# Query, key and value products from the pixels through merged matrices, with positions added to the pixels on VectorE

**Trace summary.** The page is one execution under the profiler, slowest core; times in us unless marked ns, Lnnn a source line. Parts: engine busy times, 40 slices in busy tenths (PEclk is TensorE's granted clock), DMA queues, the critical chain, the costliest instruction groups (busy, mean ns, idle before and its releaser), DMA issues. The chain is left out here.

```text
span 1381.2 us, 33034 instructions
## 1 busy us (share of the span) xinstructions
PE 1295.1 (94%) x8946; PEld 1188.9 (86%) x8947; DVE 1184.9 (86%) x3453; ACT 641.1 (46%) x1275; POOL 806.0 (58%) x811
## 2 busy tenths in 40 slices
PE   7799999999999999999999996889999989999995
PEld 6688888888888888888888886889999989999994
DVE  3589999998999989989999898988888878888885
ACT  2122323213223232132231325768877778888882
POOL 1235666656656667566665664655555546665565
PEclk9899999999999999999999999999999999999998
DMA  8501221211212112112121125889999878778872
GB/s 299 180 32 48 73 71 55 88 47 64 79 47 80 63 60 83 47 72 71 52 87 52 63 78 193 282 292 324 334 322 320 297 242 253 249 236 245 246 242 97
DMA packets 84857, 209.34 MB, mean 152 GB/s; under 512 B 15872, under 2 KB 25376, under 8 KB 84256
## 3 DMA queue, kind: packets, MB, share of 16 engines
q1 hardware_dynamic: 58624, 135.20, 31.0%
q0 software_dynamic: 26176, 73.47, 14.1%
HBM read 97.42 MB, written 84.90 MB: 132 GB/s over the span
## 5 line engine op out<-in xcount | busy, mean ns | idle before, releaser
L1407 POOL DMA_INDIRECT records<-rec,place_of x256 | 267.3, 1044 | 130.0 <-issue 67.9
L1646 PE MATMUL pair<-x_hi,w_sb 128*128 128x256 f32 x1152 | 227.7, 290 | 9.3 <-DMA w_sb<-every 8.4
L1667 PE MATMUL pair<-every,g_hi 128*128 x1152 | 223.3, 287 | 9.0 <-DVE raw L1796 6.0
L785 ACT ACTIVATE kt_sb<-pair,key_scale 128x256 f32<-128x256 f32 x128 | 50.1, 474 | 377.0 <-PE pair L551 377.0
L1839 POOL DMA_INDIRECT partial<-raw,row_of x144 | 142.3, 988 | 110.0 <-DVE raw L1796 74.2
L1646 PEld LDWEIGHTS pair<-x_hi,w_sb 128*128 128x128 f32 x1152 | 186.9, 194 | 12.1 <-DMA w_sb<-every 5.4
L1839 POOL DMA_INDIRECT out<-raw,row_of x144 | 144.2, 1002 | 90.2 <-DVE raw L1796 46.0
L1667 PEld LDWEIGHTS pair<-every,g_hi 128*128 128x128 f32 x1152 | 186.9, 194 | 11.2 <-issue 11.0
L1667 PE MATMUL pair<-every,g_lo 128*128 x576 | 164.4, 285 | 0.0
L1646 PE MATMUL pair<-x_lo,w_sb 128*128 128x256 f32 x576 | 164.2, 285 | 0.0
L1709 ACT ACTIVATE pair<-pair,b_sb 128x256 f32<-128x256 f32 x288 | 118.7, 448 | 60.8 <-PE pair L1646 38.4
(11 more groups left out here) (205 smaller groups left out, 3262.6 us busy)
## 6 DMA issues: line engine op xcount, KB each, us to landing
x_in<-records SPq DMA_DIRECT2D x144, 272.0 KB
w_sb<-every SPq DMA_DIRECT2D x72, 512.0 KB
raw<-partial SPq DMA_DIRECT2D x72, 256.0 KB
x_sb<-x_fm SPq DMA_DIRECT2D x32, 512.0 KB, 3.6
records<-rec,place_of POOLq DMA_INDIRECT x258, 2.4
raw<-w SPq DMA_DIRECT2D x16, 256.0 KB, 5.0
records<-pads SPq DMA_DIRECT2D x2, 1904.0 KB
records<-pads SPq DMA_DIRECT2D x14, 272.0 KB
```

The lines of the kernel that those rows point to most:

```text
L1407: pool.indirect_dma_start(records, bass.IndirectOffsetOnAxis(ap=place_of[:, j, n, c:c + 1], axis=0), rec[:, j, c, :], None).then_inc(scatt ...
L1646: mm = pe.matmul(hidden(j)[:, f, rows], w[:, h, k, f * P:(f + 1) * P], x[:, o, k, rows], start=(n == 0), stop=(n == 3 * KC - 1))
L1667: mm = pe.matmul(dst, x[:, o, k, c * P:(c + 1) * P], w, start=(n == 0), stop=(n == 3 * KC - 1))
```

**Timings so far.**

| | before |
|---|---|
| time, median of 3 runs | 1384.72 us (1381.55 to 1387.57) |
| the profiled execution's own time | 1383.03 us |
| its span in the trace | 1381.2 us |
| mean granted TensorE clock | 0.984 |
| TensorE busy | 1295.1 us (94%) |
| VectorE busy | 1184.9 us (86%) |
| ScalarE busy | 641.1 us (46%) |
| GpSimd busy | 806.0 us (58%) |

**Task.**

```python
restored = patches(x) + positions                 # 16 images x 1024 x 256
h = restored @ dense_w + dense_b                  # the tokens
h = concat([cls_tok, h], axis=1)
n = layernorm(h)
Q, K, V = rope(n @ W_Q), rope(n @ W_K), n @ W_V
h = h + (einsum('bqd,bkd->bqk', Q, K) * decay_mask) @ V
h = h + moe(layernorm(h), router_w, w1, b1, w2, b2)   # softmax, top 2 of 8 experts
```

**Modification.** The layer norm's mean is taken out of the dense matrix ahead of time. The centred dense matrix is then multiplied with the query, key and value matrices during setup, and keys, values and queries are made from the pixels with these merged matrices. The dense product h0 stays, for the residual and the moments. VectorE adds the positions to the pixels in place, between the second and third state step, where the low part of a was made before; the addition to h0 now adds only the bias. The bias of keys and queries enters as a per-partition operand of the rotary products, which become eight instructions instead of four; that of values enters as a product over two rows. The split pixels have two buffers instead of one. The transposes of h0 and both halves of a are gone from the turn.

```diff
 def project(i, j):                                  # TensorE
-    x = [... for half in (x_hi, x_lo)]
+    x = [... for half in (x_hi[j], x_lo[j])]
...
-def transpose_a(i, j):
-    wait(pe, h1_done, 2 * both(i, j, -2))
-    pe.wait_ge(h0_done, 2 * own(i, j))
-    for k in range(KC):
-        for c in range(TILES):
-            mm = pe.transpose(pair[3][:, k, c * P:(c + 1) * P], h0[:, j, c, k * P:(k + 1) * P], ident_sb[:, :])
-        mm.then_inc(at_mm, 1)
...
 def features(i, j, m):
-    x = (lambda k: a_hi[:, k, :]), (lambda k: a_lo[:, k, :])
+    x = (lambda k: x_hi[j][:, k, :]), (lambda k: x_lo[j][:, k, :])
...
-            pe.wait_ge(a_hi_done, 2 * both(i, j))
...
-    low_ready = (lambda: pe.wait_ge(a_lo_done, 2 * both(i, j))) if m == 1 and f == 0 else None
-    split_product(dst[:, f, :], x, w, False, low_ready).then_inc(done, 1)
+    split_product(dst[:, f, :], x, w, False).then_inc(done, 1)
...
 def values(i, j):
-    x = [... for half in (a_hi, a_lo)]
-    mm = split_product(own_bank(pair[2], pair[3], c), x, w, True)
+    x = [... for half in (x_hi[j], x_lo[j])]
+    dst = own_bank(pair[2], pair[3], c)
+    pe.matmul(dst, ones_row[0:2, :], bias_pair[0:2, :], start=True, stop=False)
+    mm = split_product(dst, x, w, True, begin=False)
...
-def position(part, dst):                            # TensorE, setup, twice
-    for c in range(TILES):
-        at = (part * TILES + c) * P
-        for k in range(KC):
-            mm = pe.matmul(own_bank(*dst, c), pos_sb[:, k, at:at + P], dense_sb[:, k, :], ...)
...
+def merge(dst, weight):                             # TensorE, setup, for query and key, then for value
+    for k in range(KC):
+        for j in range(KC):
+            mm = pe.matmul(dst(k), dense_t[:, j, k * P:(k + 1) * P], weight(j), start=(j == 0), stop=(j == KC - 1))
+    mm.then_inc(merged_mm, 1)
...
 def high_x(i, j):                                   # ScalarE
-    act.wait_ge(x_loaded, 16 * own(i, j))
-    wait(act, h0_mm, 2 * own(i, j, -1))
-    wait(act, x_lo_done, own(i, j, -1))
-    act.activation(x_hi[:, :, :], x_sb[:, :, :], ACT.Copy).then_inc(x_hi_done, 1)
+    act.wait_ge(x_summed, own(i, j))
+    wait(act, q_mm, 2 * own(i, j, -2))
+    act.activation(x_hi[j][:, :, :], x_sb[:, :, :], ACT.Copy).then_inc(x_hi_done, 1)
...
-def split_a(i, j):
-    wait(act, q_mm, 2 * own(i, j, -1))
-    copy_banks(lambda m: a_hi[:, m, :], pair[3], at_mm, 2 * both(i, j, -1), a_hi_done)
...
-def add_position(i, j):                             # VectorE
+def take_h0(i, j):
     wait(dve, h1_done, 2 * both(i, j, -2))
     for m, buf in enumerate((pair[0], pair[2])):
         dve.wait_ge(h0_mm, 2 * own(i, j, -1) + m + 1)
-        at = j * TILES + 2 * m
-        dve.tensor_tensor(h0[:, j, 2 * m:2 * m + 2, :], buf[:, :, 0:DX], posw[:, at:at + 2, :], ALU.add)
+        dve.tensor_tensor(h0[:, j, 2 * m:2 * m + 2, :], buf[:, :, 0:DX],
+                          bias_sb[:, :].unsqueeze(1).to_broadcast([P, 2, DX]), ALU.add).then_inc(h0_done, 1)
+
+def add_position(i, j):
+    dve.wait_ge(x_loaded, 16 * own(i, j))
+    dve.tensor_tensor(x_sb[:, :, :], x_sb[:, :, :], pos_sb[:, :, j * W:(j + 1) * W], ALU.add).then_inc(x_summed, 1)
...
-def low_a(i, j):
-    wait(dve, q_mm, 2 * own(i, j, -1))
-    for m in range(2):
-        dve.wait_ge(a_hi_done, 2 * both(i, j, -1) + m + 1)
-        dve.tensor_tensor(a_lo[:, m, :], pair[3][:, m, :], a_hi[:, m, :].bitcast(F32), ALU.subtract)
...
 def rotate(i, j, m):
     for dst, table in ((by_cos, tables), (by_sin, tables + 1)):
-        ins = dve.tensor_tensor(dst[:, m, :, :], src[:, :, :],
-                                rope_sb[:, table, j:j + 1, :].to_broadcast([P, 2, W]), ALU.mult)
+        for f in range(KC):
+            ins = dve.scalar_tensor_tensor(dst[:, m, f, :], src[:, f, :], qk_bias[:, 1 - m, f:f + 1],
+                                           rope_sb[:, table, j, :], ALU.add, ALU.mult)
     ins.then_inc(rope_mult, 1)
...
 def turn(i, j):                                     # VectorE
...
     if lives(i, j, 1):
-        add_position(image(i, j, 1), parity(j, 1))
+        take_h0(image(i, j, 1), parity(j, 1))
...
     if lives(i, j, 0):
         states(i, j, state_tiles(j)[:2])
-    if lives(i, j, 1):
-        low_a(image(i, j, 1), parity(j, 1))
+    if lives(i, j, 2):
+        add_position(image(i, j, 2), j)
     if lives(i, j, 0):
         states(i, j, state_tiles(j)[2:])
```

More of the change, by code:

```diff
@@ L161, in phase1 @@
         x_sb = sb("x_sb", [P, KC, W])
-        x_hi = sb("pixels_hi", [P, KC, W], F32R)
-        x_lo = sb("pixels_lo", [P, KC, W], F32R)
+        x_hi, x_lo = [None, None], [None, None]
+        x_hi[0] = sb("pixels_hi0", [P, KC, W], F32R)
+        x_lo[0] = sb("pixels_lo0", [P, KC, W], F32R)
         dense_hi = sb("dense_hi", [P, KC, DX], F32R)
         dense_lo = sb("dense_lo", [P, KC, DX], F32R)
-        posw = sb("posw", [P, S // P, DX])
+        pos_sb = sb("pos_sb", [P, KC, S])
+        sb("pixels_end", [P, 64])
         qkv_hi = sb("qkv_hi", [P, QKV], F32R)
         qkv_lo = sb("qkv_lo", [P, QKV], F32R)
-        a_hi = sb("a_hi", [P, KC, W], F32R)
-        a_lo = sb("a_lo", [P, KC, W], F32R)
+        x_hi[1] = sb("pixels_hi1", [P, KC, W], F32R)
+        x_lo[1] = sb("pixels_lo1", [P, KC, W], F32R)
         rope_sb = sb("rope_sb", [P, 4, NJ, W])
@@ L214, in phase1 @@
         before_states = z_sb[:, 1:, :, :].rearrange("p c k n -> p (c k n)")
-        pos_sb = before_states[:, 0:KC * S].rearrange("p (k s) -> p k s", k=KC)
-        qkv_sb = before_states[:, KC * S:KC * S + QKV]
+        qkv_sb = before_states[:, 0:QKV]
         def query_key(buf):
@@ L268, in phase1 @@
         s0 = sb("s0", [P, 1])
+        dense_c, bias_c = by_cos[:, 0, :, D:2 * D], by_cos[:, 1, :, D:D + P]
+        a0_t = by_sin[:, 1, 1, 0:D].rearrange("p (k n) -> p k n", k=KC)
+        sums = sb("sums", [P, KC + 1])
+        qk_bias = sb("qk_bias", [P, 2, KC])
+        bias_hi = sb("bias_hi", [P, DX], F32R)
+        bias_pair = sb("bias_pair", [P, DX], F32R)
+        ones_row = sb("ones_row", [P, P], F32R)
         early_loaded, loaded = sem("early_loaded"), sem("loaded")
@@ L274, in phase1 @@
         half_set = sem("half_set")
-        mean_set, mean_mm, centred = sem("mean_set"), sem("mean_mm"), sem("centred")
+        mean_set, sums_done, centred = sem("mean_set"), sem("sums_done"), sem("centred")
+        x_summed, merged_mm, ones_set = sem("x_summed"), sem("merged_mm"), sem("ones_set")
+        bias_mm, bias_split = sem("bias_mm"), sem("bias_split")
         qkv_split = sem("qkv_split")
@@ L280, in phase1 @@
         ext_mm, ext_done = sem("ext_mm"), sem("ext_done")
-        posw_mm, posw_done = sem("posw_mm"), sem("posw_done")
         h0_mm, h0_done = sem("h0_mm"), sem("h0_done")
@@ L288, in phase1 @@
         cls_normed, normed = sem("cls_normed"), sem("normed")
-        at_mm, a_hi_done, a_lo_done = sem("at_mm"), sem("a_hi_done"), sem("a_lo_done")
+        at_mm, cls_turned = sem("at_mm"), sem("cls_turned")
         q_mm, k_mm, v_mm = sem("q_mm"), sem("k_mm"), sem("v_mm")
@@ L454, in tensor, with split_product @@
         def tensor(pe, experts):
-            def split_product(dst, x, w, x_stationary, low_ready=None):
+            def split_product(dst, x, w, x_stationary, begin=True):
                 passes = [(k, 0, b) for k in range(KC) for b in (1, 0)] + [(k, 1, 0) for k in range(KC)]
                 for n, (k, a, b) in enumerate(passes):
-                    if a == 1 and k == 0 and low_ready:
-                        low_ready()
                     lhs, rhs = (x[a](k), w[b](k)) if x_stationary else (w[b](k), x[a](k))
-                    mm = pe.matmul(dst, lhs, rhs, start=(n == 0), stop=(n == len(passes) - 1))
+                    mm = pe.matmul(dst, lhs, rhs, start=(begin and n == 0), stop=(n == len(passes) - 1))
                 return mm
@@ L489, in project @@
                 for c in range(TILES):
-                    x = [lambda k, half=half: half[:, k, c * P:(c + 1) * P] for half in (x_hi, x_lo)]
+                    x = [lambda k, half=half: half[:, k, c * P:(c + 1) * P] for half in (x_hi[j], x_lo[j])]
                     w = [lambda k, half=half: half[:, k, :] for half in (dense_hi, dense_lo)]
@@ L494, in project @@
                         mm.then_inc(h0_mm, 1)
-            def transpose_a(i, j):
-                wait(pe, h1_done, 2 * both(i, j, -2))
-                pe.wait_ge(h0_done, 2 * own(i, j))
-                for k in range(KC):
-                    for c in range(TILES):
-                        mm = pe.transpose(pair[3][:, k, c * P:(c + 1) * P], h0[:, j, c, k * P:(k + 1) * P],
-                                          ident_sb[:, :])
-                    mm.then_inc(at_mm, 1)
             def features(i, j, m):
                 dst, done = ((pair[0], q_mm), (pair[1], k_mm))[m]
-                x = (lambda k: a_hi[:, k, :]), (lambda k: a_lo[:, k, :])
+                x = (lambda k: x_hi[j][:, k, :]), (lambda k: x_lo[j][:, k, :])
                 if m == 1:
```

(204 more changed lines are left out.)

**Forecast.** The prediction took a shared TensorE-VectorE loop to bound each token-stage turn: +0.5 us a turn over 32 turns, +16 us, less a setup start 10 us earlier, net about +6 us, giving 1390 us, range 1374 to 1402.

**Outcome.** Run time went up by 1.9%.

The change makes the kernel slower: 1411.63 us median (1406.42 to 1416.60, 4 runs) against 1384.88 us before (4 runs), a ratio of 1.0194 (95% interval 1.0150 to 1.0238). The prediction was 1390 us with a range to 1402. The profiled execution of the changed kernel took 1416.6 us, 5 us above its median.

What follows compares the result with a forecast made beforehand.

Steps and rivals of the forecast that it cites:

- where TensorE has slack: Token-stage turn: the four short bias products of the values were said to fall in TensorE's slack; no time was given for them.
- the loop of before: Token-stage turn: TensorE from rotary to state product, about 8 us, plus VectorE back to the rotary product, about 17 us.
- VectorE's growth: Rotary products in VectorE's stretch of a turn: eight of 512 columns instead of four of 1,024, 0.72 us more.
- The sum for VectorE: VectorE's stretch of a turn: rotary products +0.72 us; low half of a swapped for the position addition, -0.06 us.
- The forecast sum: Whole turn: +0.72 - 0.06 - 0.15 = +0.5 us, over 32 turns +16 us.
- The transposes: TensorE's stretch of a turn: eight dropped, about 0.9 us, credited only 0.15 us because state products need ScalarE's key copies.
- The strongest counter-case: Transposes' whole 0.9 us returns each turn, offsetting VectorE's growth; setup's gain stays, about 1373 us; faster was given 0.19.
- The setup: Before the turns: two rounds of position products go, keys no longer await low a; first rotary product 10 us earlier.

**Why the prediction was wrong.**

The forecast was 1390 us; the kernel took 1411.63 us, slower by 26.75 us.

**The main cause: the values' bias enters as a matrix product of two rows, and this product costs 0.51 us instead of one more product's 0.13 us.** A turn has four of them, one for each tile of 128 tokens. The prediction said of them only that they lie where TensorE has slack, and gave them no price. That is the step that failed. A tile of values takes 1.24 us from start to start instead of 0.73 us, so about 2.05 us a turn are added. TensorE had only about 0.8 us a turn of waiting to give (9.3 us in twelve turns), and the dropped transposes gave back some 0.3 us; that leaves about 0.95 us, and the turn grew by 0.93 us. With the two-row products, and so the values' bias, left out the kernel took 1391.31 us. With the same bias in a product of 128 rows, 126 of them zero, it took 1393.11 us; a tile then takes 0.86 us. The two-row shape alone is therefore worth 1411.63 - 1393.11 = 18.5 us. The tile's rows show the time lost on either side of the two-row product, where TensorE changes between a shape of 2 x 128 and one of 128 x 128. The Trainium skill's page "TensorEngine Tiling (Array Packing)", section Key Properties, says that changing the tiling mode drains TensorE; these tiles agree with it if a product of two rows counts as another mode, which no row shows. The change there and back costs about 0.38 us here (0.51 - 0.13).

**Which loop sets the turn was taken over from before.** The forecast kept the loop of before, from VectorE's rotary products through TensorE to the state product and back, and added up what changed in it. But TensorE's additions pushed it past its slack. After the change TensorE never waits for the rotary product in the 300 us looked at (before, 9.3 us), and a turn takes 25.87 us instead of 24.94. With the four long rotary products of before put back, and the two-row products kept, a turn still took 25.84 us, and the kernel 1407.44 us. So VectorE's growth, on which the forecast rested, is hidden in the changed kernel. That the forecast leaned to a few microseconds slower was luck as to the direction, since its reason is not the one that acted.

**The sum for VectorE was right in kind and too large.** Eight rotary instructions instead of four do take 0.72 us more: from start to start a pair of 512 columns takes 1.32 us, one instruction of 1,024 columns 1.14 us. The forecast sum was +0.5 us a turn. With the two-row products left out, which brings VectorE's loop back, the turn was 25.24 us, +0.30 against before; with the old rotary products as well, so without the bias of queries and keys, it was 24.91 us, and the kernel took 1377.87 us, 0.55% faster than before. Only 0.33 us of the 0.72 us counted. The rows of one turn in each of these two kernels say why, though no run tests it by itself: among the small instructions of the experts' routing VectorE runs into GpSimd, which combines the keys. An instruction on 64 elements ended 0.08 us after GpSimd's in both kernels, whether VectorE came earlier or later; where GpSimd was already through, it took 0.22 us instead of 1.18 us. The Trainium skill's page "SBUF — State Buffer", section "SBUF: two separate sides", describes a port pair that VectorE and GpSimd share as an exclusive lock; the common ends agree with it.

**The transposes were judged rightly in kind, and too small.** The forecast credited 0.15 of their 0.9 us, since the state products wait for ScalarE's copies of the keys. After the change TensorE waits 0.55 us a turn for these copies, a wait that had not been there, so about 0.3 us came back, twice the credit. The strongest counter-case, that all of the 0.9 us comes back, did not happen.

**The setup was mis-sized.** The forecast had the first rotary product 10 us earlier; it came 1.6 us earlier, at 44.44 instead of 46.03 us, and the first masking 1.1 us. The products of the positions went, but VectorE's part of the setup moved behind new work. VectorE's timeline in the changed kernel:

```profile
34.14 0.42 DVE L1106 TENSOR_TENSOR bias_pair<-pair,bias_hi 2x264 fp32r<-2x264 f32 x1 [7.87 <-ACT bias_hi L813]
...
39.25 0.42 DVE L1118 TENSOR_TENSOR by_sin<-by_sin 128x256 f32<-128x256 f32 x1
...
43.31 1.22 DVE L901 TENSOR_TENSOR pixels_lo<-x_sb,pixels_hi 128x1024 fp32r<-128x1024 f32 x1
44.44 1.40 DVE L912 SCALAR_TENSOR_TENSOR by_cos<-pair,qk_bias,rope_sb 128x512 f32<-128x512 f32 x2
```

VectorE waits 7.87 us for the bias rows, which TensorE makes only after the merged matrices and the first dense product. Behind that wait come the class token's steps (39.25 to 43.4 us), and only then the first rotary product, which waits for nothing else. The forecast counted what the setup loses and gave no price to the bias rows that it gains, nor to what VectorE does behind them.

**What to carry to other kernels.**

Price every instruction that a change adds, small ones most of all, and by its shape: a product of few rows between full ones can cost several of its neighbours, and filling it up with zero rows can be cheaper, as it was here by 18.5 us. When two engines share a loop with about a microsecond of slack each, work out each engine's own total after the change before adding up terms in the loop of before. Work that is removed in front of a wait returns only what that wait leaves.

**What the runs showed of the hardware that was not expected.**

A product of 2 rows by 264 columns between products of 128 rows lengthened a group of six by 0.51 us; with 128 rows it lengthened it by 0.13 us, one ordinary step. A VectorE instruction on 64 elements a partition took 1.18 to 1.19 us while GpSimd added two tiles of 512 columns, and ended 0.08 us after GpSimd did, in both turns shown; in a turn where GpSimd was through it took 0.22 us.
